# First transfers in waves from two queues, the latent products moved ahead in the setup, and a new timetable of parts, in a macaron block with sparse attention

## The chip, the cores and the metric

One core of a Trainium2 chip runs the whole kernel. The metric is the device time of one execution in microseconds (us); lower is better. TensorE is called PE here, VectorE DVE, ScalarE ACT, GpSimd POOL and SyncE SP, as in the profile.

## The reference

The input x is 2 sequences of 1024 tokens with 128 features, in float32. Three layers follow one another, each with a layer norm ahead of it and a residual sum behind it:

```
x = x + 0.5 * ffn(norm(x));  x = x + attn(norm(x));  x = x + 0.5 * ffn(norm(x))
ffn(x)  = (silu(x Wg^T) * (x Wu^T)) Wd^T      # 128 -> 384 -> 128, weights int32 / 127
attn(x): c_kv = x W_dkv (32), kr = x W_kr (32), c_q = x W_dq (64)
  I[t,s] = sum_h w_h relu(q_i[t,h] . k_i[s])   # 4 index heads of 64
  idx[t] = the 96 highest of I[t,:], the last 64 positions always among them, none of the future
  keys and values of the chosen 96 rows; 8 heads of 64 + 32 with rotated part pope(softplus(.))
  softmax over the 96, weighted sum of the values, times W_out
```

Since the last 64 positions are always chosen, 32 rows a token remain to be picked by value.

## The kernel before

**Tiles.** The 2048 tokens are 16 tiles of 128, eight a sequence (tile n; n // 8 is the sequence). All of x lies in `xs`. The attention of a tile goes in four duos d of 32 tokens, since a token has its own 32 picked keys.

**Parts.** Each engine runs a list of parts. For a tile: `stat1`, `norm1`, `gate1`, `act1`, `hid1`, `sum1` are the first feed-forward layer; `statm`, `normm`, `proj` the norm and projections of the attention; `index0` to `index3` the scores I, `pick0` to `pick3` on DVE the 32 highest of them, eight at a time (`MAX`, `MAX_INDEX`, `MATCH_REPLACE`), after which a `STREAM_TRANSPOSE` writes the row numbers to `idxT`; `query`, `rope0/1`, `queryT0/1`, `krow`, `keysT`, `cwin` the queries and the local keys. For each duo: `key` (DVE rotates the gathered keys in `gath`, PE transposes them, ACT copies them), `score`, `weigh`, `turn`, `value`. Then `mix` (output product and residual), and `norm2`, `gate2`, `act2`, `hid2`, `sum2` for the second feed-forward layer. One-time parts are `ffn_w` (feed-forward weights scaled and transposed), `latent` (transposes of the latent weights), `products` (40 small products of them, eight heads), `fold` (the query weight made of them), and `angles`, `sines`, `trig` (the tables of cosines).

**Order.** Nothing is scheduled at run time. `TIMETABLE` gives each part of each tile on each engine a place in a row of places, and `run_parts` emits the engine's instructions in that order; an engine executes them in order and waits at each for its semaphores. So a wait holds up all that stands behind it on its engine.

**Gathers.** POOL issues 376 indirect DMAs, 8 a duo (L583), which fetch the picked rows from `key_table` in HBM to `gath`, tile after tile. It waits for `idxT` of the tile, for the tile's rows in the table, and, since `gath` has four slots (`RING`), for the last `value` of tile n-4. Some duos of tiles 0 to 2 and 8 to 11 (`hot`) are not gathered but picked out by products on PE.

**First transfers.** SP issues tile 0 of x, the gate and down weights, the five projection weights, then the remaining 15 tiles in eight DMAs. ACT issues twelve DMAs before its first computation: `delta`, the up weight, the identity (part of `cst`), the rest of `cst` (masks and cosines, 596 KB), `iw_b`, and six latent weights.

## Time and profile before

| | us |
|---|---|
| median of 3 runs | 660.66 (657.44 to 661.26) |
| profiled execution, its own time | 661.67 |
| its span, first to last instruction | 659.9 |
| PE / DVE / ACT / POOL busy | 498.4 / 494.1 / 435.5 / 368.5 |
| mean granted clock of TensorE | 0.847 of full speed |

The span is the time between the first and the last instruction; 1.8 us lie around it. A busy time counts the time in which at least one instruction of the engine was running; the DMAs that an engine issues are not counted. The granted clock is the share of the full 2.4 GHz that TensorE was given; it goes back and forth between full and half speed.

### The profile page before, as it was taken

How to read it: one execution, taken by the hardware profiler on the slowest of the kernel's cores; microseconds unless marked ns; L12 is line 12 of the kernel's file. 1: busy time of each engine (PE TensorE's matmuls, PEld its weight loads, DVE VectorE, ACT ScalarE, POOL GpSimd, SP SyncE). 2: the span in 40 equal slices, each digit the busy share in tenths (PEclk: the TensorE clock that was granted, in tenths of full speed). 3: DMA queues.
4: the chain of work that ended last, by engine and by line, in shares of the span. 5: the costliest groups of instructions: out<-in, count | busy, mean ns of one | idle time of the engine just before them, and what ended most of it. 6: DMA issues, size and time to landing. Idle time of an engine off the chain costs nothing. (4 is left out here: it accounts for less than half of the span.)

```text
span 659.9 us, 18504 instructions
## 1 busy us (share of the span) xinstructions
PE 498.4 (76%) x6864; PEld 366.0 (55%) x6864; DVE 494.1 (75%) x1639; ACT 435.5 (66%) x1370; POOL 368.5 (56%) x380
## 2 busy tenths in 40 slices
PE   2886768687769697787888878888878589678863
PEld 1565537465456473565666647566565375456653
DVE  3248799998886959878688978897986966864442
ACT  3347657867757485687878676848667387486761
POOL 0000177777777777777724170777777777337700
PEclk9976878996958679797979798989987789678986
DMA  9011223111111111131304012211111111001100
GB/s 176 17 35 49 69 49 92 28 30 27 29 32 27 27 31 29 28 65 34 93 16 148 7 28 75 94 28 33 27 32 26 29 32 33 16 15 32 29 8 8
DMA packets 32808, 27.83 MB, mean 42 GB/s; under 512 B 16592, under 2 KB 22352, under 8 KB 32720
## 3 DMA queue, kind: packets, MB, share of 16 engines
q0 software_dynamic: 12032, 12.34, 9.4%
q1 hardware_dynamic: 18336, 12.80, 7.3%
q10 hardware_dynamic: 2352, 1.51, 1.1%
q8 instruction: 55, 0.90, 0.6%
q14 instruction: 33, 0.27, 0.1%
HBM read 24.93 MB, written 1.69 MB: 40 GB/s over the span
## 5 line engine op out<-in xcount | busy, mean ns | idle before, releaser
L583 POOL DMA_INDIRECT gath<-key_table,idxT x376 | 368.3, 980 | 257.4 <-issue 146.5
L1230 PE MATMUL ps_i<-kiT,qiT 128*128 128x512 f32 (+5 forms) x192 | 75.0, 511 | 11.7 <-ACT kiT L685 7.6
L780 ACT ACTIVATE pr<-sm,nmx 128x208 f32<-128x208 f32 x128 | 58.9, 462 | 25.5 <-DVE nmx L1088 24.8
L789 ACT ACTIVATE pr<-pr,rden 128x208 f32<-128x208 f32 x128 | 52.6, 459 | 17.9 <-DVE rden L1098 17.5
L1283 PE MATMUL ps_tk<-cst,gath 128*128 128x128 f32 x256 | 50.4, 331 | 11.3 <-ACT kT L761 10.5
L743 ACT COPY qT<-ps_i 64x256 f32<-64x256 f32 x128 | 46.7, 365 | 17.2 <-PE ps_i L1255 16.0
L1230 PEld LDWEIGHTS ps_i<-kiT,qiT 128*128 128x128 f32 x192 | 32.1, 201 | 41.8 <-ACT pos_s L702 17.5
L1316 PE MATMUL ps_ss<-keysT,qT 64*128 64x80 f32 x256 | 33.5, 341 | 21.5 <-DVE oT L1106 20.1
L702 ACT ACTIVATE pos_s<-ps_i 128x512 f32<-128x512 f32 (+5 forms) x96 | 41.6, 453 | 11.6 <-PE ps_i L1230 10.9
L1333 PE MATMUL ps_tp<-cst,pr 128*128 128x128 f32 x128 | 39.1, 326 | 12.9 <-ACT pr L789 12.7
L761 ACT COPY kT<-ps_tk 128x512 f32<-128x512 f32 x64 | 37.3, 583 | 16.8 <-PE ps_ss L1321 11.6
L1088 DVE CUSTOM_DVE_ANT_0 sm<-ps_ss,cst 128x208 f32<-128x208 f32 x128 | 42.3, 368 | 7.9 <-PE ps_ss L1321 7.8
L936 DVE SCALAR_TENSOR_TENSOR isc<-pos_s,iw_b,isc 128x512 f32<-128x512 f32 (+5 forms) x72 | 41.3, 574 | 6.7 <-ACT pos_s L702 2.7
L1283 PEld LDWEIGHTS ps_tk<-cst,gath 128*128 128x128 f32 x256 | 36.3, 170 | 18.1 <-issue 16.3
L1356 PE MATMUL ps_ss<-prTw,c_win 80*32 80x32 f32 x1024 | 27.1, 209 | 24.5 <-DVE nmx L1088 18.6
L1202 PE MATMUL ps_f<-wdT,hid 128*128 128x128 f32 x192 | 37.3, 345 | 10.9 <-DVE hid L888 10.6
L970 DVE MAX8 top<-isc 128x8 f32<-128x96 f32 (+7 forms) x64 | 44.0, 688 | 0.2
L972 DVE FIND_INDEX8 idx<-top,isc 128x8 uint32<-128x96 f32 (+7 forms) x64 | 44.1, 689 | 0.0
L1316 PEld LDWEIGHTS ps_ss<-keysT,qT 64*128 64x128 f32 x256 | 23.6, 217 | 36.5 <-issue 33.7
L1356 PEld LDWEIGHTS ps_ss<-prTw,c_win 80*32 80x32 f32 x1024 | 20.3, 116 | 41.3 <-issue 28.6
L1202 PEld LDWEIGHTS ps_f<-wdT,hid 128*128 128x128 f32 x192 | 32.3, 247 | 17.6 <-DVE hid L888 15.2
L879 DVE SCALAR_TENSOR_TENSOR f_sig<-ps_f,f_ln 128x384 f32<-128x384 f32 x32 | 17.6, 550 | 30.6 <-ACT f_ln L660 30.5
(155 smaller groups left out, 1245.8 us busy)
## 6 DMA issues: line engine op xcount, KB each, us to landing
...
gath<-key_table,idxT POOLq DMA_INDIRECT x376, 2.5
...
out<-xs SPq DMA_DIRECT2D x64, 16.0 KB
cst<-in_shape_constants ACTq DMA_DIRECT2D x1, 596.0 KB, 4.9
...
```

What stands on the lines that cost most here:

```text
L583: pool.indirect_dma_start(gath[:, n % RING, slot(g), :], None, table[0:(n + 1) * P, :], bass.IndirectOffsetOnAxis(ap=idxT[:, n % RING, g:g ...
L743: last = nc.scalar.copy(qT[par * KD:(par + 1) * KD, r, v, :, :, e, :], src[:, par])
L780: last = nc.scalar.activation(pr[:, k % 2, q, :], sm[:, k % 2, q, :], ACT.Exp, bias=nmx[:, k % 2, q:q + 1], scale=-1.0, accum_out=den[:, k ...
L789: last = nc.scalar.activation(pr[:, k % 2, q, :], pr[:, k % 2, q, :], ACT.Copy, scale=rden[:, k % 2, q:q + 1])
L970: nc.vector.max(top8[:, e], isc[:, 0:w]).then_inc(R["top"], 1)
L972: last = nc.vector.max_index(idx[:, n % 2, e], top8[:, e], isc[:, 0:w]).then_inc(R["topi"], 1)
L1088: last = nc.vector.tensor_tensor_reduce(sm[:, k % 2, q, :], ps_s[q][:, 0:SW], m, -SCALE, 3.0e38, ALU.add, ALU.min, nmx[:, k % 2, q:q + 1])
L1202: last = nc.tensor.matmul(ps_f2[:, HID:512], hid[:, c, :], wdT[:, c, :], start=(c == 0), stop=(c == HC - 1))
L1230: nc.tensor.matmul(ps_i[1 - e][:, 0:w], qiT[:, h, :], kiT[:, b, a:a + w], start=True, stop=True).then_inc(R["iscore"], 1)
L1283: last = nc.tensor.transpose(ps_tk[:, g * P:(g + 1) * P], pair, ident)
L1316: nc.tensor.matmul(ps_s[q][:, SC:SW], qT[half, r, 1, d].rearrange("k g e f -> k (g e f)"), keysT[half, r, a:a + WIN], start=True, stop=True)
L1356: last = nc.tensor.matmul(ps_s[q][g * DC:(g + 1) * DC, OUT:OUT + GROUP * NH], keys, weights, start=(part == 0), stop=(part == 1), skip_gro ...
```

## The change

Three things. First, **the first transfers**: ACT issues three DMAs (identity, up weight, `delta`) in place of twelve. The other nine move to SP's queue, which now works in waves: tile 0, gate, down and projection weights; then a wait for the down weight; then tiles 1 and 2 of x, the six latent weights, the rest of `cst` and `iw_b`; then a wait for these two; then the remaining 13 tiles. Second, **the setup**: on PE `products` comes right behind `latent`, ahead of `hid1` of tile 0, and `normm` and `proj` of tile 0 come behind `gate1` of tile 1. On DVE `norm1` of tile 0 comes ahead of `ffn_w`. Third, **the timetable**: almost every place is new. Its numbers were found with a model of the kernel in which TensorE's clock varies.

```diff
-        "norm1": [(1, 6, 15, 22, 35, 55, 79, 144, 176, 213, 243, 286, 317, 354, 391, 426)],
+        "norm1": [(1, 5, 11, 24, 35, 79, 113, 152, 191, 215, 248, 283, 320, 367, 404, 431)],
...
-        x_in = [sem("x_first_in"), sem("x_rest_in")]
+        x_in = [sem("x_first_in"), sem("x_next_in"), sem("x_rest_in")]
...
@@ in SP's block, behind the projection weights
+            sp.wait_ge(ffn_w_in[2], 16)
+            for g in range(GROUP):
+                sp.dma_start(stripe(xs[:, 1:3, :], g), of_stripe(x[0, P:3 * P, :], g)).then_inc(x_in[1], 16)
+            for src, dst in ((w_uq, wuq_s[:, :]), (w_uk, wuk_s[:, :]), (w_uv, wuv_s[:, :]), (w_dq, wdq_s[:, :]),
+                             (w_out.rearrange("(c p) d -> p c d", p=P), wout_s[:, :, :]),
+                             (w_qr.rearrange("q (h r) -> q h r", r=DR), wq64[:, :, DC:KD])):
+                sp.dma_start(dst, src).then_inc(lat_w_in, 16)
+            sp.dma_start(cst[:, P:C_END], consts[:, P:C_END]).then_inc(cst_in, 16)
+            sp.dma_start(iw_b[:, :], iw.rearrange("(a d) -> a d", a=1).partition_broadcast(P)).then_inc(cst_in, 16)
+            sp.wait_ge(cst_in, 32)
             for b in range(BATCH):
-                lo = 1 if b == 0 else 0
+                lo = 3 if b == 0 else 0
                 for g in range(GROUP):
                     sp.dma_start(stripe(xs[:, b * TPB + lo:(b + 1) * TPB, :], g),
-                                 of_stripe(x[b, lo * P:, :], g)).then_inc(x_in[1], 16)
+                                 of_stripe(x[b, lo * P:, :], g)).then_inc(x_in[2], 16)
...
@@ in ACT's block
+            act.dma_start(ident, consts[:, 0:P]).then_inc(ident_in, 16)
+            act.dma_start(wu_i[:, :, :], w_up.rearrange("(c p) d -> p c d", p=P)).then_inc(ffn_w_in[1], 16)
             act.dma_start(delta[:, 0, :], raw_delta.rearrange("(a d) -> a d", a=1).partition_broadcast(P)).then_inc(delta_in, 16)
-            act.dma_start(wu_i[:, :, :], w_up.rearrange("(c p) d -> p c d", p=P)).then_inc(ffn_w_in[1], 16)
-            act.dma_start(ident, consts[:, 0:P]).then_inc(ident_in, 16)
-            act.dma_start(cst[:, P:C_END], consts[:, P:C_END]).then_inc(cst_in, 16)
...
@@ in DVE's stat1
-                dve.wait_ge(x_in[min(n, 1)], 16 * GROUP * (1 if n == 0 else 2))
+                dve.wait_ge(x_in[0 if n == 0 else 1 if n < 3 else 2], 16 * GROUP * (1 if n < 3 else 2))
```

**The start on PE**, behind the transposes of `latent` (the last of them is the first row), before the change (L1202 is `hid1`, L1155 and L1158 are `products`):

```order
L1147 MATMUL ps_ss<-cst,early 64x128
L1202 MATMUL ps_f<-wdT,hid 128x128 x3
L1155 MATMUL ps_tk<-early 64x32
L1158 MATMUL ps_ss<-early 32x128 x4
L1155 MATMUL ps_tp<-early 64x32
L1158 MATMUL ps_ss<-early 32x128 x4
```

After, the same lines are L1206, L1159 and L1162; L1188 is `norm1` of tile 1 and, with `xnm`, `normm` of tile 0, L1169 is `fold`:

```order
L1151 MATMUL ps_ss<-cst,early 64x128
L1159 MATMUL ps_tk<-early 64x32
L1162 MATMUL ps_ss<-early 32x128 x4
L1159 MATMUL ps_tp<-early 64x32
L1162 MATMUL ps_ss<-early 32x128 x4
```

And, further down in the same list after the change, the end of `products` and what follows it:

```order
L1162 MATMUL ps_ss<-early 32x128 x4
L1188 MATMUL ps_f<-cst,xn 128x128
L1206 MATMUL ps_f<-wdT,hid 128x128 x3
L1169 MATMUL ps_tk<-wq,wdqT 128x512
L1200 MATMUL ps_f<-xnT,wgT 128x128 x3
L1200 MATMUL ps_f<-xnT,wuT 128x128 x3
L1188 MATMUL ps_i<-cst,xnm 128x4x32
L1217 MATMUL ps_i<-xnTm,wiq 128x8x4x4 x2
```

The product `hid1` of tile 0 moved behind all 40 products, and `normm` of tile 0 (`xnm`) behind `gate1` of tile 1.

**The indices of tile 15 on DVE.** Before, from the third set of eight picks but one on (L970 to L977 are the picks, L1036 to L1041 `key` of duo 3 of tile 14, L1000 to L1017 `rope0`):

```order
L970 MAX top<-isc 128x8
L972 MAX_INDEX idx<-top,isc 128x8
L977 MATCH_REPLACE isc<-top,isc 128x960
L868 TENSOR_SCALAR xn<-xs,mv,rstd 128x128
L1088 ISA sm,nmx<-ps_ss,cst 128x208
L1088 ISA nmx 128x1
L1088 ISA sm,nmx<-ps_ss,cst 128x208
L1088 ISA nmx 128x1
L1036 TENSOR_TENSOR g_rot<-gath,trig 128x8x32
L1037 TENSOR_TENSOR g_rot<-gath,trig 128x8x16
L1038 TENSOR_TENSOR g_rot<-gath,trig 128x8x16
L1041 TENSOR_TENSOR gath<-g_rot 128x8x32
```

Thirteen rows later in the same list, the last two sets of picks and the row numbers:

```order
L970 MAX top<-isc 128x8
L972 MAX_INDEX idx<-top,isc 128x8
L977 MATCH_REPLACE isc<-top,isc 128x960
L1106 COPY oT<-ps_ss 128x2x8x4
L970 MAX top<-isc 128x8
L972 MAX_INDEX idx<-top,isc 128x8
L990 STREAM_TRANSPOSE idxT<-idx 128x32
L992 TENSOR_SCALAR idxT<-idxT 128x32
```

After, the same picks (L974 to L981; L1040 is the first row of `key` of duo 1 of tile 14):

```order
L974 MAX top<-isc 128x8
L976 MAX_INDEX idx<-top,isc 128x8
L981 MATCH_REPLACE isc<-top,isc 128x960
L1115 TENSOR_TENSOR xs<-ps_f,xs 128x128
L862 BN_STATS stats<-xs 128x6
L864 BN_AGGR mv<-stats 128x2
L974 MAX top<-isc 128x8
L976 MAX_INDEX idx<-top,isc 128x8
L981 MATCH_REPLACE isc<-top,isc 128x960
L872 TENSOR_SCALAR xn<-xs,mv,rstd 128x128
L974 MAX top<-isc 128x8
```

One row (`MAX_INDEX`) lies between these and the row numbers:

```order
L994 STREAM_TRANSPOSE idxT<-idx 128x32
L996 TENSOR_SCALAR idxT<-idxT 128x32
L1092 ISA sm,nmx<-ps_ss,cst 128x208
L1092 ISA nmx 128x1
L1092 ISA sm,nmx<-ps_ss,cst 128x208
L1092 ISA nmx 128x1
L1040 TENSOR_TENSOR g_rot<-gath,trig 128x8x32
```

Of the picks of tile 15 the last three now stand behind one another with four small rows between them, ahead of `key` of duos 1 to 3 of tile 14; before, that of duo 3 and both `rope` parts stood among them, and duos 1 and 2 ahead of them.

## Rows read from the trace of the kernel before

**Rows 1.** Windows; columns: us, PE, PEld, DVE, ACT, POOL busy, clock, DMA share, GB/s.

```profile
0.00:10.00 10.00, 0.00 (x0) 0.00 (x0) 1.71 (x8) 2.26 (x5) 0.20 (x4) 1.00 0.72 176
...
300.00:400.00 100.00, 79.91 (x1175) 61.56 (x1176) 82.25 (x308) 75.09 (x245) 49.56 (x52) 0.86 0.19 53
...
500.00:600.00 100.00, 78.15 (x1098) 53.50 (x1097) 73.74 (x219) 63.51 (x195) 62.56 (x65) 0.80 0.13 25
...
600.00:660.00 60.00, 39.51 (x794) 30.15 (x792) 22.65 (x90) 32.83 (x98) 20.04 (x21) 0.83 0.09 18
```

**Rows 2.** DMA issues: queue, kind, count, KB each, us to landing.

```profile
cst<-in_shape_constants ACTq DMA_DIRECT2D x1, 596.0 KB, 4.9
...
wg_i<-in_L_ffn_w_gate SPq DMA_DIRECT2D x1, 192.0 KB, 7.9
...
xs<-in_L_attn_x SPq DMA_DIRECT2D x4, 16.0 KB, 2.7
...
wq<-in_L_attn_W_qr ACTq DMA_DIRECT2D x1, 64.0 KB, 10.8
```

**Rows 3.** Timeline of the start: start us, duration us, engine, line, operation, [idle before].

```profile
2.21 0.46 ACTq L594 DMA_DIRECT2D cst<-in_shape_constants  x1
...
7.49 5.82 SPq L522 DMA_DIRECT2D xs<-in_L_attn_x  x8
...
10.46 0.36 DVE L820 TENSOR_SCALAR early<-wg_i 128x384 f32<-128x384 int32 x1 [0.27 <-DMA wg_i<-in_L_ffn_w_gate]
...
12.25 0.44 DVE L848 TENSOR_TENSOR trt<-cst,delta 128x272 f32<-128x272 f32 x1
...
15.09 0.29 DVE L855 TENSOR_SCALAR trig<-trig 128x272 f32<-128x272 f32 x1
...
18.20 0.37 PE L1144 MATMUL ps_ss<-cst,early 64*128 64x64 f32 x1
...
22.30 1.65 PE L1202 MATMUL ps_f<-wdT,hid 128*128 128x128 f32 x6 [1.08 <-DVE hid L888]
...
23.88 0.42 PE L1155 MATMUL ps_tk<-early 64*64 64x32 f32 x2
...
31.30 0.47 PE L1184 MATMUL ps_f<-cst,xn 128*128 128x128 f32 x1
...
32.87 2.07 PE L1165 MATMUL ps_tk<-wq,wdqT 64*128 64x512 f32 x2 [0.89 <-ACT wvo L632]
...
37.59 0.95 PE L1213 MATMUL ps_i<-xnTm,wiq 128*128 128x128 f32 x4
```

**Rows 4.** Timeline of POOL: its first gather, and the one behind its last gap.

```profile
78.28 1.16 POOL L583 DMA_INDIRECT gath<-key_table,idxT  x1 [77.84 <-DVE idxT L988]
...
586.31 0.94 POOL L583 DMA_INDIRECT gath<-key_table,idxT  x1 [17.98 <-issue]
```

**Rows 5.** Timeline of DVE: keys of tile 14, indices and last keys of tile 15.

```profile
572.01 0.42 DVE L1036 TENSOR_TENSOR g_rot<-gath,trig 128x256 f32<-128x256 f32 x1
...
585.39 0.18 DVE L992 TENSOR_SCALAR idxT<-idxT 128x32 uint32<-128x32 uint32 x1
...
627.78 0.43 DVE L1036 TENSOR_TENSOR g_rot<-gath,trig 128x256 f32<-128x256 f32 x1 [2.06 <-DMA gath<-key_table,idxT]
```

**Rows 6.** Timeline of PE: first transposes of `turn` of duos 0, 1, 3 of tile 15, the last product.

```profile
626.27 0.33 PE L1333 MATMUL ps_tp<-cst,pr 128*128 128x128 f32 x1
...
631.81 0.33 PE L1333 MATMUL ps_tp<-cst,pr 128*128 128x128 f32 x1 [1.56 <-ACT pr L789]
...
641.72 0.33 PE L1333 MATMUL ps_tp<-cst,pr 128*128 128x128 f32 x1
...
654.68 1.65 PE L1202 MATMUL ps_f<-wdT,hid 128*128 128x128 f32 x6 [4.02 <-DVE hid L888]
```

**Rows 7.** Waits: of the whole span, then of 600:660; us in total, times, longest.

```profile
DVE g_rot L1036 <- DMA gath<-key_table,idxT: 14.6, 10, 3.8
...
DVE g_rot L1036 <- DMA gath<-key_table,idxT: 4.3, 3, 2.1
```

More of the change, by code:

```diff
@@ L129 @@
-        "products": [(5,)],
-        "normm": [(7, 24, 40, 59, 90, 113, 149, 179, 209, 244, 285, 323, 348, 389, 422, 464)],
-        "fold": [(8,)],
-        "proj": [(10, 27, 42, 61, 92, 122, 153, 187, 224, 255, 288, 325, 362, 395, 431, 466)],
[4 rows of a table removed]
-        "query": [(16, 32, 50, 77, 102, 136, 164, 201, 237, 273, 300, 337, 370, 411, 445, 490)],
-        "keysT": [(18, 33, 51, 73, 109, 132, 167, 199, 240, 272, 298, 335, 371, 410, 441, 482)],
-        "cwin": [(20, 36, 53, 83, 116, 142, 181, 218, 251, 279, 316, 353, 390, 425, 458, 489)],
@@ L155 @@
-        "value": [(68, 104, 135, 165, 202, 235, 267, 304, 340, 376, 413, 448, 478, 504, 525, 544),
[3 rows of a table removed]
-        "mix": [(105, 163, 198, 230, 258, 301, 334, 377, 405, 444, 465, 483, 508, 524, 543, 557)],
[3 rows of a table removed]
+        "products": [(4,)],
+        "hid1": [(6, 12, 25, 37, 64, 97, 130, 161, 200, 225, 262, 304, 332, 377, 411, 444)],
+        "fold": [(7,)],
+        "normm": [(9, 23, 43, 62, 85, 110, 139, 177, 212, 254, 285, 310, 347, 384, 417, 457)],
+        "proj": [(10, 26, 46, 65, 88, 116, 154, 181, 220, 256, 287, 322, 360, 394, 429, 461)],
[4 rows of a table added]
@@ L163 @@
+        "key": [(39, 76, 108, 133, 163, 199, 241, 271, 305, 348, 378, 410, 448, 477, 503, 525),
[3 rows of a table added]
+        "score": [(42, 87, 117, 148, 184, 218, 250, 286, 327, 356, 395, 428, 465, 494, 517, 538),
[3 rows of a table added]
+        "turn": [(55, 99, 122, 164, 192, 224, 258, 297, 336, 374, 412, 438, 476, 502, 523, 544),
[3 rows of a table added]
+        "value": [(57, 101, 131, 167, 202, 230, 264, 301, 339, 376, 415, 442, 481, 504, 526, 545),
[3 rows of a table added]
+        "mix": [(134, 166, 201, 227, 265, 307, 334, 379, 414, 449, 478, 490, 507, 524, 543, 557)],
[3 rows of a table added]
     },
@@ L164 @@
     "ACT": {
-        "stat1": [(0, 7, 9, 11, 25, 40, 59, 86, 139, 173, 209, 247, 277, 328, 360, 413)],
+        "stat1": [(0, 6, 8, 11, 20, 35, 74, 138, 149, 191, 253, 259, 292, 332, 361, 445)],
         "sines": [(1,)],
         "ffn_w": [(2,)],
[3 rows of a table removed]
-        "latent": [(6,)],
-        "statm": [(8, 30, 35, 63, 85, 113, 121, 188, 226, 260, 292, 339, 373, 419, 448, 490)],
-        "products": [(10,)],
-        "normm": [(12, 33, 52, 73, 107, 131, 171, 205, 236, 275, 319, 361, 388, 435, 466, 512)],
@@ L196 @@
-        "weigh": [(75, 112, 146, 182, 216, 256, 294, 331, 370, 408, 452, 485, 514, 545, 570, 590),
[3 rows of a table removed]
-        "turn": [(83, 116, 152, 187, 224, 261, 296, 340, 374, 417, 453, 489, 521, 550, 572, 591),
[3 rows of a table removed]
-        "mix": [(133, 192, 228, 264, 295, 341, 376, 420, 456, 496, 515, 534, 559, 575, 594, 606)],
[3 rows of a table removed]
+        "norm1": [(3, 10, 19, 34, 48, 95, 135, 174, 219, 242, 280, 330, 360, 408, 448, 476)],
+        "gate1": [(4, 14, 26, 39, 57, 99, 143, 178, 221, 248, 284, 336, 364, 412, 450, 484)],
+        "latent": [(5,)],
@@ new lines @@
+        "act1": [(7, 16, 31, 44, 72, 111, 147, 180, 224, 250, 289, 338, 367, 416, 453, 487)],
+        "products": [(9,)],
+        "statm": [(12, 25, 36, 56, 86, 124, 154, 196, 230, 256, 300, 343, 383, 422, 458, 497)],
+        "fold": [(13,)],
+        "normm": [(15, 33, 54, 79, 102, 129, 161, 202, 244, 286, 318, 347, 387, 425, 461, 503)],
+        "proj": [(17, 37, 58, 81, 105, 136, 177, 208, 255, 290, 321, 362, 401, 438, 475, 509)],
+        "krow": [(18, 38, 59, 82, 106, 137, 190, 218, 258, 291, 331, 363, 406, 446, 483, 511)],
[4 rows of a table added]
@@ L209 @@
     "DVE": {
-        "stat1": [(0, 7, 11, 14, 23, 43, 63, 94, 153, 188, 225, 266, 296, 351, 387, 439)],
+        "stat1": [(0, 5, 8, 11, 18, 39, 72, 143, 151, 189, 257, 271, 305, 346, 388, 463)],
         "angles": [(1,)],
-        "ffn_w": [(2,)],
-        "norm1": [(3, 10, 13, 21, 40, 62, 93, 134, 187, 220, 264, 295, 347, 385, 436, 472)],
+        "norm1": [(2, 7, 10, 17, 38, 71, 140, 150, 188, 249, 270, 304, 340, 387, 456, 493)],
+        "ffn_w": [(3,)],
         "trig": [(4,)],
[3 rows of a table removed]
-        "statm": [(9, 29, 36, 67, 92, 117, 132, 202, 241, 277, 311, 364, 398, 449, 480, 525)],
@@ L259 @@
+        "spread": [(1, 3, 5, 15, 19, 21, 23)],
+        "store": [(9, 12, 13, 16, 18, 24, 26, 28, 30, 32, 33, 34, 35, 36, 37, 38)],
     },
```

67 lines of the change are left out of this document (29 added, 38 removed), and 135 rows, old and new, of the table TIMETABLE.

## Prediction

> **What bounds the kernel now.** I read the stretches first [rows 1]. From 300 to 400 us TensorE is busy 79.9%, VectorE 82.3%, ScalarE 75.1%; from 500 to 600 us 78.2%, 73.7% and 63.5%. No engine is full and none is free: each works through its list in order, and the time lost is that of waits between the lists. The two ends are looser. In the first 10 us nothing but transfers moves (DMA share 0.72, 176 GB/s, TensorE 0.00), and in the last 60 us TensorE is busy 39.5 us, 66%. Then the start, one row at a time [rows 3]: the gate weight reaches VectorE at 10.46, the transposes of `latent` begin at 18.20, `hid1` of tile 0 at 22.30, `products` at 23.88, `fold` at 32.87 and `proj` of tile 0 at 37.59. Last the gathers, since the page's own chain of waits is POOL's: the first starts at 78.28 and POOL then idles 17.98 us ahead of tile 15's first, at 586.31 [rows 4], whose row numbers were ready at 585.39 [rows 5]. Is POOL the bound, then? Its last gather lands for the `key` of VectorE at 627.78 [rows 5], and at 626.27 TensorE is only turning duo 0 of tile 15 [rows 6]. So the other engines arrive with four duos still to do when the last keys do. POOL is late by a little, and the rest is as late as POOL.
>
> **The first transfers.** The gate weight takes 7.9 us to land [rows 2], although 16 KB of x take 2.7. What lies between is 596 KB of `cst`, issued on the other queue at 2.21 and landed 4.9 us later, at 7.1 [rows 2, 3]. After the change the first wave holds 712 KB up to the down weight (x 64, identity 64, three weights of 192, `delta` 8). At the 176 GB/s of the first window that is 4.0 us; with 0.7 us to the first issue and 2.7 us for a small landing it is there at 7.4 us. Before, the gate weight came at 10.46 and the down weight behind it. On VectorE the statistics, the angles and `norm1` of tile 0 now come ahead of the weights, about 2 us of small rows that also start earlier, because ScalarE issues three DMAs before its first work and not twelve. I take the start of `ffn_w` at 7.5, 3 us earlier (1 if x of tile 0 is slow, 3.8 if nothing is in the way). All that follows up to `latent` is the same chain (10.46 to 18.20, 7.7 us), so TensorE is ready for `latent` at 15.2.
>
> The latent weights are now issued behind the wait for the down weight: four DMAs of x and six weights, at 0.73 us each (eight took 5.82 [rows 3]) 7.3 us, so the last at 14.7 at the most; it lands 2.7 to 10.8 us later, both bounds from [rows 2]. The 10.8 was measured with 1.8 MB in flight, and this wave has 672 KB to the last of these weights, so I take the near end and less issue time: 15.5 us. Then `latent` starts at 15.5, 2.7 us earlier than before.
>
> The Trainium skill (DMA: Bandwidth & Descriptors, section Queues, rings and completion order) says that an engine takes turns between queues packet by packet. That fits the slow gate weight: a row of `cst` is 4768 bytes, a row of the weight 512, so a turn each gives the weight a tenth. The same page (Issuing engines are not separate DMA queues) says that a second issuing engine saves only issue time, which speaks against emptying ScalarE's list: nine issues at some 0.5 us would be all it is worth. By that rule the start would gain only if ScalarE's first work is late. The row (7.9 us against 2.7) sides with the order of the transfers, not with who issues them.
>
> **The setup.** `latent` is 3.0 us, the copy of its result 0.8, `products` 7.42 (23.88 to 31.30 [rows 3]). So `products` runs from 19.3 to 26.7, `norm1` of tile 1 and `hid1` of tile 0 (0.5 and 1.65 us) to 28.9, and `fold` starts there and not at 32.87: 4 us earlier. What used to be ahead of `products`, the sigmoid chain of tile 0, hides beneath it now. Behind `fold` (2.07) come `gate1` of tile 1 (2.9 us) and only then `normm` of tile 0, whose copy on ScalarE stands behind the three functions of `gate1` (1.6 us). `proj` of tile 0 then starts at about 28.9 + 2.1 + 2.9 + 0.4 + 1.6 = 35.9, 1.7 us earlier than 37.59. `hid1` of tile 1 comes sooner behind it than before, so tile 1 keeps a little more. **Start: 2 us gained**, between 4 and -1.
>
> The cover has a price if it goes. `trig` stands on VectorE ahead of `act1` of tile 0, and waits for all of `cst`, now issued tenth and later in its wave, at about 13 to 15. With 4.9 us to land it is there at 18 to 20, `trig` takes 3.1 us (12.25 to 15.38 [rows 3]) and the sigmoid chain 2.3, so `hid` is ready at 23.5 to 25.5, against 27.2 when TensorE asks. Cover: 2 to 4 us. The last 13 tiles of x are issued only behind it, 5.8 us of issues, and land at 27 to 33; `stat1` of tile 3, which waits for them all, stands ahead of `sum1` of tile 0, due at 28.9. That can cost 0 to 4 us; I take 0, and the -1 above comes from here.
>
> **Tile 15 and the tail.** Before, `key` of duo 3 of tile 14 (572.01) stands among tile 15's picks; by the order shown it goes behind them, with duos 1 and 2 and both `rope` parts. Three keys of 1.3 us, 3 us of `rope` and some softmax rows make 7 to 14 us of VectorE's work that no longer lies ahead of the row numbers of tile 15. POOL's idle 17.98 us shrinks by as much. What is late next? Not POOL: TensorE and the softmax chain. The `turn`s of tile 15 come 5.5 us apart from duo 0 to 1 and 5.0 a duo from 1 to 3 (631.81 to 641.72) [rows 6], so the late keys cost 0.5 us there; VectorE waited 4.3 us for gathers in these 60 us [rows 7]. The value lies between 0.5 and 4.3; with the list of TensorE behind the last `key` longer by some softmax rows, which fill its idle places, I take **2 us**. The 18 us from the last `turn` to the end are one chain of one tile and stay.
>
> **The middle.** Of VectorE's 14.6 us of waits for gathers [rows 7] 10.3 lie earlier; gathers that start 2 us sooner take perhaps 1 of them. The rest of the new order adds and removes no work. It can only change the waits, and the trace of before doesn't show the new ones. The bound: the busy share of TensorE moves between 78.2% and 79.9% from stretch to stretch with orders of one kind [rows 1], and one point of share over the 540 us between start and tail is 7 us, to either side. TensorE does the same rows at a granted clock of 0.86 in one stretch and 0.80 in another, which is part of that. Since the picks of tiles 9, 10 and 15 stand earlier by several us of VectorE's work, I lean to the good side and take **3 us**, from -7 to 7.
>
> **The sum** is 2 + 2 + 1 + 3 = 8 us from 661.67, 653.7 for an execution like the profiled one. That one was 1.0 above the median of the runs, so the median becomes 652.7; I say 653. About 1%, 6.6 us, is what a measurement of this kernel can tell from no change.
>
> **Rivals.** *A: POOL was the bound* (15 in 100). Then closing the idle 17.98 us moves the end by 14, and the start by 2 more: 660.7 - 14 - 2 - 1 = 643.7. For it: the page's chain of waits runs through POOL's gathers up to the last of them. Against it: four duos left at 627. *B: the gains are swallowed* (27). TensorE's list has the same work, waits come back elsewhere, and of the start only 1 us reaches the end: 660. For it: the middle is as tight before as after, and the start's gain shrinks from 4 to 1.7 within 5 us. *C: slower* (13). One mechanism: the waves come too late. If `cst` lands at 24 rather than 19, `act1` of tile 0 waits for `trig`, `hid1` of tile 0 comes 3 us late on TensorE, and the last x, landing at 37, holds `sum1` of tile 0 for 8 us more; it decides from the point where `cst` lands after 21. Less the 4 us by which the setup is ahead, that is 4 lost; with the middle at its bad end (7) and the tail as forecast, 660.7 + 4 + 7 - 2 = 669.7. The forecast has 45.
>
> **How the numbers follow.** The forecast's own range is 647 to 659. Down to 643 it takes in A, up to 664 all of B and the nearer part of C; outside lie some 2 in 10. Faster by over 1% is below 654.1: all of A and 8 in 10 of the forecast's cases, about 0.5. Slower by over 1% is above 667.3, most of C: 0.1. Between them 0.4.
>
> **What the next profile would show.** The start: `ffn_w` on VectorE near 7.5, `latent` near 15.5, `products` ending near 27, `proj` of tile 0 near 36; `ffn_w` at 9 or later would say that the queue was not the reason. `stat1` of tile 3 without a wait of more than 1 us. The first gather at about 76. POOL's idle time ahead of tile 15 under 8 us, and `turn`s of tile 15 some 5 us apart. If TensorE's share from 100 to 600 us leaves 77 to 81%, or its clock 0.80 to 0.90, the term of the middle is wrong, and with it most likely the prediction.

## The result, and the profile after

The changed kernel takes 640.95 us (median of 4 runs, 639.87 to 642.75); the kernel before, on the same chip, 659.05 (4 runs, 657.03 to 661.26). The ratio is 0.9727, 95% interval 0.9682 to 0.9772: 18.1 us faster, where 8 were forecast and 643 was the low end of the range. The profiled execution took 642.75 us with a span of 640.9, 19.0 below the 659.9 of before, at the same mean clock (0.846, before 0.847).

The stretches of the changed kernel, with columns as in [rows 1], to which all but the second row answer (from 100 to 200 TensorE was busy 77.76 us in the kernel before):

```profile
0.00:10.00 10.00, 2.15 (x9) 1.78 (x9) 3.17 (x15) 5.63 (x10) 0.20 (x4) 1.00 0.47 129
...
100.00:200.00 100.00, 75.17 (x988) 53.22 (x985) 83.82 (x271) 68.51 (x219) 76.22 (x79) 0.81 0.16 40
...
300.00:400.00 100.00, 81.75 (x1325) 63.79 (x1323) 86.16 (x316) 77.47 (x252) 50.06 (x50) 0.90 0.22 63
500.00:600.00 100.00, 77.17 (x1315) 57.33 (x1313) 75.46 (x236) 67.51 (x210) 68.95 (x72) 0.85 0.13 29
600.00:641.00 41.00, 26.16 (x437) 20.56 (x436) 10.95 (x44) 17.53 (x54) 0.00 (x0) 0.67 0.03 7
```

VectorE is 3.9 points busier from 300 to 400, ScalarE 4.0 points from 500 to 600, and GpSimd has nothing left behind 600, where it had 20.04 us. The start: DMA issues of its first 40 us, with KB and us to landing, then its timeline, against [rows 2, 3]:

```profile
cst<-in_shape_constants SPq DMA_DIRECT2D x1, 596.0 KB, 4.3
...
wg_i<-in_L_ffn_w_gate SPq DMA_DIRECT2D x1, 192.0 KB, 2.8
...
wq<-in_L_attn_W_qr SPq DMA_DIRECT2D x1, 64.0 KB, 3.4
...
iw_b<-in_L_attn_idx_w SPq DMA_DIRECT2D x1, 2.0 KB, 4.8
```

```profile
6.42 0.35 DVE L824 TENSOR_SCALAR early<-wg_i 128x384 f32<-128x384 int32 x1
...
14.15 0.37 PE L1148 MATMUL ps_ss<-cst,early 64*128 64x64 f32 x1
...
16.56 3.73 SPq L533 DMA_DIRECT2D xs<-in_L_attn_x  x8
16.64 0.44 DVE L852 TENSOR_TENSOR trt<-cst,delta 128x272 f32<-128x272 f32 x1 [8.65 <-DMA iw_b<-in_L_attn_idx_w]
17.96 0.42 PE L1159 MATMUL ps_tk<-early 64*64 64x32 f32 x2 [0.83 <-ACT wdqT L620]
...
24.45 0.42 PE L1159 MATMUL ps_tp<-early 64*64 64x32 f32 x2
...
27.07 2.07 PE L1169 MATMUL ps_tk<-wq,wdqT 64*128 64x512 f32 x2
...
33.93 1.19 PE L1217 MATMUL ps_i<-xnTm,wiq 128*128 128x128 f32 x4 [1.72 <-ACT xnTm L653]
```

The gate weight lands in 2.8 us and not 7.9, the last latent weight in 3.4 and not 10.8. But the weight was not alone in being late. Ahead of `ffn_w` VectorE computes the angles from `delta`, and these wait for ScalarE's first computation. That row of VectorE in the kernel before, then ScalarE's first computation in the changed one:

```profile
9.22 0.18 DVE L826 TENSOR_SCALAR delta<-delta 128x16 f32<-128x16 f32 x1 [2.42 <-ACT delta L604]
```

```profile
4.69 0.22 ACT L608 ACTIVATE delta<-delta 128x16 f32<-128x16 f32 x1 [1.20 <-DMA delta<-in_L_attn_raw_delta]
```

So VectorE had waited 2.42 us for ScalarE, which computed nothing before its twelve DMAs were issued (at 7.65), and then only 0.27 us for the gate weight [rows 3]. The earlier weight alone would have moved `ffn_w` by some 0.3 us (estimate, from that 0.27); it took both, the shorter list of DMAs on ScalarE and the earlier landing, to move it by 4.0. `fold` starts 5.8 us earlier than at 32.87 and `proj` of tile 0 3.7 us earlier than at 37.59. GpSimd's first gather, the first of tile 11 and the first of tile 15 (start, duration, idle time before), against [rows 4]:

```profile
73.02 1.08 POOL L594 DMA_INDIRECT gath<-key_table,idxT  x1 [72.57 <-DVE idxT L992]
...
395.67 1.10 POOL L594 DMA_INDIRECT gath<-key_table,idxT  x1 [30.03 <-DMA key_table<-rows]
...
553.31 1.04 POOL L594 DMA_INDIRECT gath<-key_table,idxT  x1 [0.30 <-issue]
```

In the kernel before these three stand at 78.28, 413.00 and 586.31. Tile 15 begins 33 us earlier and without a gap. Its row numbers, first and last key on VectorE, against [rows 5]; then on TensorE `turn` of its duos 0, 1 and 3 and the last product, against [rows 6]; then the waits of the whole span, against [rows 7]:

```profile
550.09 0.43 DVE L996 TENSOR_SCALAR idxT<-idxT 128x32 uint32<-128x32 uint32 x1
...
564.75 0.43 DVE L1040 TENSOR_TENSOR g_rot<-gath,trig 128x256 f32<-128x256 f32 x1
...
595.07 0.43 DVE L1040 TENSOR_TENSOR g_rot<-gath,trig 128x256 f32<-128x256 f32 x1
```

```profile
606.84 0.33 PE L1337 MATMUL ps_tp<-cst,pr 128*128 128x128 f32 x1
...
608.95 0.33 PE L1337 MATMUL ps_tp<-cst,pr 128*128 128x128 f32 x1 [0.27 <-ACT pr L793]
...
619.37 0.42 PE L1337 MATMUL ps_tp<-cst,pr 128*128 128x128 f32 x1
...
635.77 1.65 PE L1206 MATMUL ps_f<-wdT,hid 128*128 128x128 f32 x6 [4.02 <-DVE hid L892]
```

```profile
DVE g_rot L1040 <- DMA gath<-key_table,idxT: 7.2, 5, 3.7
```

The last gather ends at 593.66 (before 626.18). Behind it lie 47.2 us, where 33.7 lay before: of the 32.5 us by which the gathers end earlier, 13.5 are given back to a longer tail.

### The profile page after: what moved, and what is told of

Same layout as the page of the kernel before. It is cut to its first block, busy times and chain, and to the rows that moved or that the text cites. A ratio compares the mean times of both kernels' runs of the same rounds, so it can differ in the third digit from the quotient of the medians.

```text
span 640.9 us, 18508 instructions
## 1 busy us (share of the span) xinstructions
PE 486.9 (76%) x6864; PEld 360.7 (56%) x6864; DVE 493.2 (77%) x1639; ACT 431.8 (67%) x1370; POOL 368.6 (58%) x380
## 4 chain that ended last, share of the span: by engine, by line
PE 20%; DVE 17%; ACT 6%; issue 5%; POOL 3%; DMA 0%; DVEq 0%; ACTq 0%
PE ps_f L1200 3%; PE ps_i L1234 3%; POOL gath L594 3%; DVE idx L976 3%; PE ps_f L1375 2%; DVE top L974 2%; DVE isc L981 2%; PE ps_ss L1320 1%; PE ps_f L1206 1%; PE ps_ss L1325 1%; DVE isc L940 1%; DVE sm L1092 1%; PE ps_tk L1287 1%; PE ps_ss L1360 1%; ACT pr L784 1%
## 5 line engine op out<-in xcount | busy, mean ns | idle before, releaser
L594 POOL DMA_INDIRECT gath<-key_table,idxT x376 | 368.4, 980 | 224.8 <-issue 121.6
L1234 PE MATMUL ps_i<-kiT,qiT 128*128 128x512 f32 (+5 forms) x192 | 72.4, 500 | 5.0 <-ACT pos_s L706 2.0
L1092 DVE CUSTOM_DVE_ANT_0 sm<-ps_ss,cst 128x208 f32<-128x208 f32 x128 | 42.5, 369 | 15.3 <-PE ps_ss L1325 14.6
L1287 PE MATMUL ps_tk<-cst,gath 128*128 128x128 f32 x256 | 42.7, 293 | 14.7 <-ACT kT L765 9.4
L1206 PE MATMUL ps_f<-wdT,hid 128*128 128x128 f32 x192 | 37.5, 345 | 11.1 <-DVE hid L892 10.8
L1337 PE MATMUL ps_tp<-cst,pr 128*128 128x128 f32 x128 | 37.8, 317 | 10.4 <-ACT pr L793 10.4
L1287 PEld LDWEIGHTS ps_tk<-cst,gath 128*128 128x128 f32 x256 | 30.4, 149 | 25.1 <-issue 17.6
L974 DVE MAX8 top<-isc 128x8 f32<-128x96 f32 (+7 forms) x64 | 44.2, 690 | 0.2
L1259 PE MATMUL ps_i<-cst,qrow 128*128 128x128 f32 x128 | 27.2, 352 | 21.7 <-DVE qrow L1021 18.8
L1206 PEld LDWEIGHTS ps_f<-wdT,hid 128*128 128x128 f32 x192 | 31.7, 242 | 16.9 <-DVE hid L892 14.2
L1200 PE MATMUL ps_f<-xnT,wgT 128*128 128x128 f32 x192 | 37.5, 345 | 3.7 <-ACT xnT L653 3.5
```

The costliest lines, as they stand in the source:

```text
L594: pool.indirect_dma_start(gath[:, n % RING, slot(g), :], None, table[0:(n + 1) * P, :], bass.IndirectOffsetOnAxis(ap=idxT[:, n % RING, g:g ...
L974: nc.vector.max(top8[:, e], isc[:, 0:w]).then_inc(R["top"], 1)
L1092: last = nc.vector.tensor_tensor_reduce(sm[:, k % 2, q, :], ps_s[q][:, 0:SW], m, -SCALE, 3.0e38, ALU.add, ALU.min, nmx[:, k % 2, q:q + 1])
L1200: last = nc.tensor.matmul(dst[:, c * P:(c + 1) * P], w[:, c, :], xnT[k][:, :], start=True, stop=True)
L1206: last = nc.tensor.matmul(ps_f2[:, HID:512], hid[:, c, :], wdT[:, c, :], start=(c == 0), stop=(c == HC - 1))
L1234: nc.tensor.matmul(ps_i[1 - e][:, 0:w], qiT[:, h, :], kiT[:, b, a:a + w], start=True, stop=True).then_inc(R["iscore"], 1)
```

## Experiments

Medians are device microseconds, ratios are against the kernel before on the same chip, with their 95% interval. Over the chips used, the medians of the kernel before lie between 659.05 and 661.81, and single runs of it scatter by some 2.5 us. The gain of one experiment over another can be taken from the medians or from the ratios; where the two disagree, both are given, and the truth is known no better than that. In the expectations, theory S says that the transfers carry the start by themselves and O that they need the new order; L says that the lists of all engines set the time and G that GpSimd's gathers do.

### Which part of the change carries the gain

**The transfers and the order apart.** `e1_transfers` has the new transfers with the old `TIMETABLE`, `e2_table` the reverse.

```diff
 e1_transfers, against the changed kernel (every row of TIMETABLE alike)
-        "norm1": [(1, 5, 11, 24, 35, 79, 113, 152, 191, 215, 248, 283, 320, 367, 404, 431)],
+        "norm1": [(1, 6, 15, 22, 35, 55, 79, 144, 176, 213, 243, 286, 317, 354, 391, 426)],
 e2_table: the same two lines the other way, in the kernel before
```

> The changed transfers with the timetable of before, setup order included. If the transfers alone carry the start (theory S), the first work moves up by 3.5 to 4 us and most of the 5.3 us by which the first gather moved shows: about 655 where before gives 660. If the transfers help only with the new setup order (theory O), the sigmoid chain of tile 0, which stands ahead of the products in the old list and behind the cosine tables on VectorE, now waits for the constants that land near 16.5 us: hid1 of tile 0 stays near 22 us and the time is 658 to 660.

> The transfers of before with the new timetable and setup order. If the gains of the start and of the lists simply add, it loses what the transfers gave, 4 to 6 us against the changed kernel: 645 to 647. If the new timetable needs the early start, more is lost: 650.

Measured: 659.62, ratio 0.9985 (0.9954 to 1.0015), and 645.54, ratio 0.9763 (0.9712 to 0.9813). Both fell where they were expected, the first where theory O had it. By themselves the transfers are worth nothing that these runs can tell; behind the new order they are worth 4.6 us by the medians (645.54 to 640.95, two chips) and 2.4 by the ratios, whose intervals overlap. The timeline of `e1_transfers` shows why:

```profile
6.17 0.35 DVE L824 TENSOR_SCALAR early<-wg_i 128x384 f32<-128x384 int32 x1
...
21.91 1.65 PE L1206 MATMUL ps_f<-wdT,hid 128*128 128x128 f32 x6 [5.66 <-DVE hid L892]
23.49 0.42 PE L1159 MATMUL ps_tk<-early 64*64 64x32 f32 x2
```

The weights are there 4.3 us earlier, but in the old order TensorE's `hid1` of tile 0 stands ahead of `products`, and its sigmoid chain stands behind `trig`, which now waits for the constants. TensorE idles 5.66 us, and `products` starts at 23.49, before at 23.88 [rows 3].

**Seams.** These kernels have the changed kernel's transfers, and its order for all parts that start before a given time in its trace; the parts left over follow in the old order.

```diff
 DVE's "pick0" in h285; up to tile 7 the places are the changed kernel's, from tile 8 on the old ones
-        "pick0": [(28, 53, 77, 102, 124, 162, 202, 234, 289, 326, 356, 403, 440, 480, 526, 557)],
+        "pick0": [(28, 53, 77, 102, 124, 162, 202, 234, 287, 331, 363, 404, 444, 486, 524, 569)],
```

> The changed transfers and the new order of the first parts (all that starts before 30 us), then the order of before. If the gain of the start reaches the end whole, 5 us off before: 655. If the old lists swallow it, as the prediction's rival B has it, 658 to 660.

> The changed kernel's order on every engine for all that starts before 190 us, then all that is left in the order of before (changed transfers throughout). Theory L: the new lists gain in every stretch; at 190 us the changed kernel is about 9 us ahead of before, and the rest of the old order gains nothing more: 650 to 653, plus whatever the seam costs. Theory G (the gain is POOL's closed gaps at tiles 9, 10, 11 and 15, all behind 300 us): no more than the start's 3.5 us, 656.

> The same with the seam at 380 us, where the changed kernel is about 15 us ahead of before. Theory L: 645. Theory G: the gaps ahead of tiles 9 and 10 are closed by then, that ahead of tile 15 is not, 648 to 650. If the gain of the last stretch (6 us at 585 us, 3 of them given back in the tail) is real, 3 us more than the changed kernel: 644.

> The new transfers and the new order of parts for all that starts before 285 us, the old order behind that. The seams at 190 and 380 us gave 657.0 and 648.9. Theory L (the new lists do their work piece by piece, gain spread over 190 to 380): about 653, halfway. Theory G (the gain lies in the one place at 280 to 345 us, where the new order closes GpSimd's two idle stretches ahead of tiles 9 and 10): still 656 to 658 here, since this seam lies ahead of them.

> The new transfers and order for all that starts before 470 us, the old order behind that, tile 15's late row numbers and GpSimd's 18 us of idle time ahead of tile 15 included. If the time is set by when tile 11's gathers begin (395.7 us in the changed kernel), 641 to 644. If the last third's own order is worth the 8 us that the seam at 380 us left, 647 to 650.

Measured, with the profiled execution's first gathers of tiles 11 and 15 and its span:

| new order up to | median | ratio (95%) | tile 11 | tile 15 | span |
|---|---|---|---|---|---|
| none, `e1_transfers` | 659.62 | 0.9985 (0.9954 to 1.0015) | 410.0 | 582.6 | 655.9 |
| 30 us, `e3_setup` | 656.53 | 0.9954 (0.991 to 0.9998) | 405.3 | 578.4 | 651.5 |
| 190 us, `h190` | 657.01 | 0.9947 (0.9912 to 0.9983) | 403.7 | 576.2 | 653.3 |
| 285 us, `h285` | 652.29 | 0.9887 (0.9855 to 0.9919) | 403.1 | 576.3 | 649.3 |
| 380 us, `h380` | 648.91 | 0.9851 (0.9778 to 0.9924) | 396.9 | 569.4 | 642.6 |
| 470 us, `h470` | 647.94 | 0.9775 (0.9738 to 0.9812) | 394.6 | 569.3 | 646.4 |
| the changed kernel | 640.95 | 0.9727 (0.9682 to 0.9772) | 395.7 | 553.3 | 640.9 |

The start, transfers included, is worth 3 to 4 us, the stretch from 30 to 190 nothing, from 190 to 380 us 8 by the medians and 6 by the ratios. What lies behind 380 is worth 8 by both. How these 8 divide at 470 is not settled: 1 and 7 by the medians, 5 and 3 by the ratios; against `e11_half_head` below, which was run on the chip of `h470` and has the changed kernel's order to its end, the last part is 5. A seam may cost something itself, and most steps have an error of 3 to 5 us. Of the theories neither had all: `e3_setup` lies between its two, `h190` gained nothing over the start, as G had it and against L; `h285` came out halfway, as L had it; `h380` is where G put it, and `h470` where a last third worth its own price should be.

**The last stretch alone.** `b380` is the kernel before, its transfers too, with the new order only behind some 395 us.

```diff
 DVE's "pick0" in b380: old up to tile 11, new from tile 12 on
-        "pick0": [(30, 52, 74, 103, 135, 168, 201, 240, 287, 331, 363, 404, 444, 486, 524, 569)],
+        "pick0": [(30, 52, 74, 103, 135, 168, 201, 240, 287, 331, 363, 404, 440, 480, 526, 557)],
```

> The kernel before up to about 395 us (its transfers, its order), and the new order only behind that, tile 15's earlier row numbers and turns included. If the last third of the new order is worth its 8 us by itself, 652 to 653; if it can be kept only by cores that come to it with the earlier part's lead in hand (a list that waits for what isn't ready yet), 658 or more.

Measured: 657.9, ratio 0.9957 (0.9923 to 0.9991), 2 to 3 us, where the same stretch gave 8 behind `h380`. The difference of some 5 us has an error nearly as large. GpSimd came to tile 11 at 407.97 there, 12 us later than in the changed kernel, and had no gap of over 4 us from there to its end at 605.9. That the last stretch is worth less when the gathers come to it late is suggested by this and not shown; it made me look at GpSimd.

### Gathers or lists

**GpSimd's gap closed in the old lists.** `e6_picks15` moves the four picks of tile 15 on VectorE right behind `index3`.

```diff
 DVE, tile 15's place in the rows (the parts between now follow the picks)
-        "pick0": 569   "pick1": 573   "pick2": 583   "pick3": 585
+        "pick0": 568   "pick1": 569   "pick2": 570   "pick3": 571
```

> Before, with nothing changed but VectorE's list: the four sets of picks of tile 15 stand right behind index3 of tile 15, ahead of the key of duo 3 of tile 14 and of both rope parts of tile 15. Its row numbers come some 10 us earlier and POOL's idle 18 us ahead of tile 15 shrinks to about 8. If POOL was the bound (rival A, theory G), the time falls by 6 to 10 us, to about 652. If the lists of the other engines are (theory L), by 0 to 2: 658 to 660.

Measured: 667.22, ratio 1.0089 (1.0058 to 1.0119), slower by 6 to 7 us, which neither theory had, although the gathers of tile 15 start 10 us earlier. Its gap, its largest wait of TensorE, and its stretch from 560 to 600 (the profiled execution was the slowest of seven, 671.91):

```profile
575.85 0.94 POOL L583 DMA_INDIRECT gath<-key_table,idxT  x1 [8.89 <-issue]
```

```profile
PE ps_ss L1356 <- DVE nmx L1088: 30.4, 16, 15.2
```

```profile
560.00:600.00 40.00, 19.24 (x287) 14.14 (x276) 25.10 (x66) 18.25 (x56) 23.79 (x26) 0.68 0.10 22
```

TensorE waits 15.2 us in one piece for a softmax row behind the picks, and is busy 19.24 us of 40; in the kernel before it is 29.18, in the changed one 33.94. So this move alone doesn't show what the gap is worth: it puts another wait in its place. In the new order the picks come earlier too, with other work for TensorE and ScalarE beside them.

**The gap put back into the new order, and another one.** GpSimd is held ahead of tile 15 in `e4_hold15` and ahead of tile 9 in `e5_hold9`.

```diff
 e4_hold15
-                    pool.wait_ge(R["value"], ND * (n - RING) + ND)
+                    pool.wait_ge(R["value"], ND * (n - RING) + ND + (3 if n == TILES - 1 else 0))
 e5_hold9, behind that line
+                if n == TPB + 1:
+                    pool.wait_ge(R["topi"], 4 * (n + 1) + 4)
```

> The changed kernel with POOL held ahead of tile 15 until duo 2 of tile 12 has its values (564.2 us in the changed kernel's trace, where the gathers started at 553.3): a gap of 11 us is put back. Theory G: 8 to 11 us slower, 650. Theory L, with 47 us between the last gather and the end in the changed kernel against 34 before: 0 to 2 us slower, 641 to 643.

> The changed kernel with POOL held ahead of tile 9 until the row numbers of tile 10 are there (344 us in place of 329.4): a gap of 15 us is put back as before had it, and tile 10's gathers start 10 us late. Theory G: the time rises by several us, 645 or more. Theory L: the keys of tile 9 are taken up at 360 us only, 20 us behind their gathers, so nothing changes: 641.

Measured: 652.74, ratio 0.9898 (0.9836 to 0.9961), and 639.32, ratio 0.9668 (0.9604 to 0.9732). With a gap of 13.3 us tile 15's gathers start 10.4 us later, and that costs 11 to 12 us (8.7 between the profiled executions); a gap of 16.3 us ahead of tile 9 costs nothing. The first is what G had, the second what L had. First GpSimd's gap and VectorE's waits for gathers in `e4_hold15`, then the gaps ahead of tiles 9 and 11 in `e5_hold9`:

```profile
563.70 0.94 POOL L594 DMA_INDIRECT gath<-key_table,idxT  x1 [13.32 <-PE ps_ss L1360]
```

```profile
DVE g_rot L1040 <- DMA gath<-key_table,idxT: 20.3, 5, 11.4
```

```profile
344.42 1.44 POOL L596 DMA_INDIRECT gath<-key_table,idxT  x1 [16.25 <-DVE idx L978]
...
394.97 0.97 POOL L596 DMA_INDIRECT gath<-key_table,idxT  x1 [19.92 <-DMA key_table<-rows]
```

In `e5_hold9` tile 11 starts at 394.97 all the same, since it waits for its own key row. What GpSimd loses ahead of tile 11 it gets back there.

**Half the gathers.** Both kernels with GpSimd issuing only every second gather; the other slots of `gath` hold 0.5, which GpSimd writes once at the start in some 7 us. Half of the gathered rows are left out of the computation.

```diff
-                for g in [g for d in indirect(n) for g in range(2 * GROUP * d, 2 * GROUP * (d + 1))]:
+                for g in [g for d in indirect(n) for g in range(2 * GROUP * d, 2 * GROUP * (d + 1)) if g % 2 == 0]:
...
-                    dve.wait_ge(gathered[r][d], 16 * 2 * GROUP * times)
+                    dve.wait_ge(gathered[r][d], 16 * GROUP * times)
```

> The kernel before, with GpSimd issuing only the even four of every eight gathers; the odd slots hold 0.5, written once at the start. Half of the gathered rows are left out of the computation. GpSimd's turns through the gathers halve to some 20 us a tile. Theory L (the lists of VectorE, TensorE and ScalarE set the time, the gathers only where they end): at most 5 us faster, 655 to 660. Theory G (the gathers' rate, with the idle stretches between tiles, sets it): faster by 10 us or more, 650 or less.

> The changed kernel with the same edit: only the even four of every eight gathers are issued, half of the gathered rows are left out of the computation. Theory L: 636 to 641, and 15 to 18 us below the kernel before with the same edit. Theory G: the two kernels with half the gathers stand within 10 us of each other.

Measured: 649.81, ratio 0.9836 (0.9807 to 0.9865), and 632.44, ratio 0.957 (0.9534 to 0.9606). GpSimd's busy time falls from 368 to 193 us and VectorE waits for no gather any more, yet the kernels gain only 10.5 and 8.5 us (10 by the ratio), and they stay 17.4 apart. So nearly the whole difference between the two kernels is there without a wait for gathers: the lists carry it. Full gathers hold the end some 10 us later than half of them do, in both kernels. The level of each run missed theory L: the kernel before gained 10.5 where L allowed 5, as G had it, and the changed one stands 4 us below L's range; the 17.4 between them is L's. GpSimd at tile 15 in `e7_half_before`:

```profile
577.16 0.94 POOL L584 DMA_INDIRECT gath<-key_table,idxT  x1 [37.21 <-issue]
```

That is 9.2 us earlier than in the kernel before, and the span is 9.7 us shorter (650.2). From this row to the end it is 73.0 us, in the kernel before 73.6, although the half turn of tile 15 takes 20 us less. So the gain is made ahead of tile 15, and in the old order the end doesn't wait for the gathers of tile 15, as far as one execution of each shows (the same stretch varies by 4 us between kernels below): the lists behind its row numbers are as long.

**Which gathers.** Every second gather left out in tiles 11 to 15 (`e10_half_tail`) or 1 to 10 (`e11_half_head`) alone, and GpSimd held ahead of tile 11 (`e9_hold11`), all in the changed kernel.

```diff
 e10_half_tail (e11_half_head: n < TPB + 3)
-                for g in [... range(2 * GROUP * d, 2 * GROUP * (d + 1))]:
+                for g in [... range(2 * GROUP * d, 2 * GROUP * (d + 1)) if g % 2 == 0 or not (n >= TPB + 3)]:
 e9_hold11
+                if n == TPB + 3:
+                    pool.wait_ge(table_in[(n + 1) % RING], 16 * ((n + 1) // RING + 1))
```

> The changed kernel with only the even four of every eight gathers issued in tiles 11 to 15, all of them before. Half of the gathered rows of these five tiles are left out of the computation. If GpSimd's turn there stands ahead of the lists by the 8.5 us that half the gathers in all tiles gave, 632 to 634; if those 8.5 us came from tiles 1 to 10, 639 to 641.

> The other half of that: only the even four of every eight gathers in tiles 1 to 10, all of them behind. Half of the gathered rows of those tiles are left out of the computation. If the gathers ahead of tile 11 play no part in the time, 639 to 642, with tile 11's first gather still at 394 to 397 us; if they do, 632 to 635 and tile 11's gathers start earlier.

> The changed kernel with GpSimd held ahead of tile 11's gathers until tile 12's key rows have landed too, some 12 us later (407 instead of 395.7 us). If GpSimd's turn through tiles 11 to 15 is the bound, it comes 12 us later everywhere behind that: 651 to 654. If the lists of the other engines are the bound there, a rise of 3 us or less: 641 to 644.

Measured: 633.53, ratio 0.9562 (0.95 to 0.9624); 642.92, ratio 0.971 (0.9672 to 0.9749); 653.38, ratio 0.9869 (0.9828 to 0.991). The first gather of tile 11 in `e9_hold11`:

```profile
407.61 0.94 POOL L596 DMA_INDIRECT gath<-key_table,idxT  x1 [42.14 <-DMA key_table<-rows]
```

11.9 us later there, and 12.4 us later at the end by the medians, 9.4 by the ratios, 8.7 between the profiled executions. `e11_half_head` came out 1 us above its range with tile 11 at 394.0, the other two inside theirs. So from tile 11 on GpSimd's turn is the bound of the changed kernel, and most of a delay there reaches the end; ahead of tile 11 it isn't. It is the bound by little: half the gathers from tile 11 on gain 7 us (11 by the ratios), and half of all of them hardly more (8.5, by the ratios 10), so behind that the lists are the bound. From the first gather of tile 11 to the end it is 245.2 us in the changed kernel, 244.0 in `b380`, 244.5 in `e5_hold9` and 242.0 in `e9_hold11`. In the kernels with the old last stretch the end follows the point where tile 15's row numbers are ready and its first gather starts: 73.6 us in the kernel before, 73.0 to 73.3 in four kernels of the table (`e1_transfers`, `e3_setup`, `h285`, `h380`) and 77 in `h190` and `h470`; by `e7_half_before` that is the length of the lists and not of the gathers. The lists set when both these first gathers can start, and so the gain comes from the lists; behind tile 11 the gathers pass most of it on.

### What holds tile 11, and a faster kernel

Then why does tile 11 start at 395.7? Its last row numbers are ready at 386.9 (L996), and VectorE's `krow` has its key row ready at 368.4 us. But the row is stored by a DMA of SyncE's list, and there it stands behind the part `spread` of tile 10, which copies that tile's picks for the `hot` products and waits until VectorE has made the masks of tile 9. VectorE's and SyncE's timelines in the changed kernel, then SyncE's in the kernel before:

```profile
368.12 0.29 DVE L925 TENSOR_TENSOR krow<-k_rot 128x32 f32<-128x32 f32 x2
...
386.86 0.18 DVE L996 TENSOR_SCALAR idxT<-idxT 128x32 uint32<-128x32 uint32 x1
...
387.52 1.42 DVE L1077 TENSOR_SCALAR hot<-early,cst 128x1024 bf16<-128x1024 uint32 x2
```

```profile
389.01 0.37 SPq L577 DMA_DIRECT2D early<-picks_scratch  x1
389.49 0.44 SPq L541 DMA_DIRECT2D key_table<-rows  x1
```

```profile
406.37 0.37 SPq L566 DMA_DIRECT2D early<-picks_scratch  x1
406.85 0.83 SPq L530 DMA_DIRECT2D key_table<-rows  x1
```

The row waits 21 us in a queue, in both. `e12_row11_after` and `e13_row11_before` exchange the two places.

```diff
 SP, e12_row11_after (e13_row11_before: the same two numbers)
-        "krow": [(0, 2, 4, 6, 7, 8, 10, 11, 14, 17, 20, 22, 25, 27, 29, 31)],
-        "spread": [(1, 3, 5, 15, 19, 21, 23)],
+        "krow": [(0, 2, 4, 6, 7, 8, 10, 11, 14, 17, 20, 21, 25, 27, 29, 31)],
+        "spread": [(1, 3, 5, 15, 19, 22, 23)],
```

> The changed kernel with two neighbours of SyncE's list exchanged, so that tile 11's key row goes to memory ahead of the picks of tile 10 that wait for VectorE. The row then goes at about 369 us, and the gathers of tile 11 wait only for their row numbers (386.8 us): they begin at about 388 instead of 395.7. If GpSimd's turn from there is the bound, the kernel ends 8 us earlier, 633 to 635, about where half the gathers of tiles 11 to 15 put it; if the lists behind are as late, 639 to 641.

> The same exchange in the kernel before: tile 11's gathers begin at about 401 instead of 413 us. There tile 15's gathers wait for their row numbers, which come from the lists at 585 us, 17 us after GpSimd has nothing left to do, so an earlier turn is lost in that wait: 657 to 661. If GpSimd's turn were the bound there too, 648 to 650.

Measured: 634.4 (6 runs, 633.32 to 637.18), ratio 0.9627 (0.9578 to 0.9677), and 658.56, ratio 0.9992 (0.9957 to 1.0026). SyncE and GpSimd in `e12_row11_after`, then GpSimd at tiles 11, 12 and 15 in `e13_row11_before`:

```profile
367.76 0.33 SPq L541 DMA_DIRECT2D key_table<-rows  x1
...
386.53 1.31 POOL L594 DMA_INDIRECT gath<-key_table,idxT  x1 [19.27 <-DVE idxT L996]
```

```profile
399.95 0.94 POOL L583 DMA_INDIRECT gath<-key_table,idxT  x1 [5.14 <-issue]
439.18 0.94 POOL L583 DMA_INDIRECT gath<-key_table,idxT  x1 [8.00 <-issue]
580.87 0.94 POOL L583 DMA_INDIRECT gath<-key_table,idxT  x1 [17.91 <-issue]
```

Two numbers exchanged give 6.6 us in the new order (640.95 to 634.40, on two chips, and by the ratios too, whose intervals just don't overlap), where tile 11's gathers start 9.1 us earlier: as ahead, most of it reaches the end, here 247.8 us behind that gather. In the old order they give nothing that can be told from no change (1 us or less): of the 13 us by which tile 11's gathers start earlier, GpSimd waits 8.0 ahead of tile 12, and tile 15's start 5.4 us earlier. Both kernels came out as expected. `e12_row11_after` is faster than both kernels of this case.

## Why the prediction was wrong, step by step

**The direction** came out as told: the start is earlier, the gap ahead of tile 15 is gone, the kernel is faster. What failed are two terms of the sum, the last tile's and the middle's, and both through one sentence of the first paragraph: "POOL is late by a little, and the rest is as late as POOL".

- **The start: right, a little small.** I had `ffn_w` at 7.5, `latent` at 15.5, `fold` at 28.9, `proj` of tile 0 at 35.9; measured 6.4, 14.2, 27.1 and 33.9. The term of 2 us measured 3.5 (`e3_setup` against the kernel before on its chip, 660.0 to 656.53, or 3.0 by the ratio, with an interval from 0 to 6). `ffn_w` and `latent` came a little earlier than the best that I had allowed. The Trainium skill (DMA: Bandwidth & Descriptors, Queues, rings and completion order) has queues take turns packet by packet. The trace fits that and doesn't show the turns themselves: the same 192 KB took 7.9 us beside the constants and 2.8 without them. Where I sided with the order of the transfers and not with who issues them, I was half right, since VectorE's wait of 2.42 us was for ScalarE. The constants landed at 15.4 (11.08 + 4.3), and `trig`, which also waits for the 2 KB of `iw_b` behind them, started at 16.6, not at 18 to 20. So the price of the waves (rival C) was never near: `hid` is ready at 22.6, and TensorE asks for it at 25.7.
- **The cover was in the order, not in the transfers.** That the sigmoid chain of tile 0 hides beneath `products` I had right, and `e1_transfers` shows its price: without it the whole start is gone. I had counted both edits into one term and so didn't say that one alone gives nothing.
- **Waits for gathers, 1 us: not a term.** They fell from 14.6 to 7.2 us. But `e4_hold15` and `e9_hold11` have 20.3 and 21.8 with a GpSimd that is late, and `e2_table` 12.7 at 645.5: the sum of these waits doesn't follow the time.
- **The middle, 3 us: too small.** From 30 to 470 us the seams give 9 us by the medians (`e3_setup` to `h470`) and 12 by the ratios, none of it from 30 to 190: outside the bound of 7 that I took from the spread of TensorE's busy share. That share didn't show the sign: it went from 79.9 to 81.8% from 300 to 400, from 78.2 to 77.2% from 500 to 600, and from 77.8 to 75.2% from 100 to 200. Stretch by stretch it left the 77 to 81% that I had named as the mark of a wrong term, but taken over 100 to 600 us as one stretch it is 77.9%, before 78.6%, inside it. So a busy share is a poor mark here, whichever way it is read. What the sum left out is the wait ahead of tile 11. I had read only the last of GpSimd's gaps; the kernel before has four, of 15.1, 16.0, 17.3 and 18.0 us, the third ahead of tile 11, whose gathers now start at 395.7 and not at 413.0. The row that sets it: `hot` of tile 9 on VectorE, behind which tile 11's key row goes out, ends at 388.9 and not at 406.3.
- **The last tile, 2 us: the step that failed.** It measured 7 us by the medians (`h470` against the changed kernel), 5 against `e11_half_head`, 3 by the ratios; with the middle, what lies behind 30 us gave 15 us by either count, where the sum had 2 + 1 + 3 = 6. Of the signs GpSimd's idle time under 8 us came true (0.3), the spacing of the `turn`s did not: they stand 2.1, 7.4 and 3.1 us apart, not some 5. I had seen that GpSimd's 18 us close, and asked what is late next in the *old* list: `turn`s 5.5 and 5 us apart, then the same chain. For the old lists it isn't refuted: there the lists are as long as the gathers behind tile 15's start (73.0 us in `e7_half_before`), and `e6_picks15`, which closes half the gap, loses 6 to 7 us to another wait. But the new order puts other work beside the picks (TensorE is busy 33.94 us of 40 from 560 to 600, before 29.18) and leaves more work for behind the last gather, 47 us against 34. So 33 us of earlier gathers became 19 us of earlier end, 3 to 7 of them by this last stretch. I priced a moved gap by the neighbours it had before the move.
- **Rival A, "POOL was the bound", 643.7 us,** came nearest in its number, and that is luck in part: it gave 14 us to the closed gap ahead of tile 15, where the last stretch measured 3 to 7. In its reason it is half right: of the last part of the kernel before it isn't true (an earlier tile 11 gives nothing, `e13_row11_before`; by `e7_half_before` half of tile 15's turn gives nothing), but from tile 11 on it is true of the changed kernel (`e9_hold11`, `e10_half_tail`). Rival B had the gains swallowed, which is what happens to the small edits alone: the transfers (1 us or less), the last stretch (3), the key row (1 or less). The new order as a whole keeps its gain without the transfers (`e2_table`, 14.5 us).

**What stays open.** Which of the hundreds of moved parts between 190 and 380 us give the 8 us was not tried part by part; that it is the lists and not the gathers there, `e8_half_after` and `e11_half_head` show for the stretch as a whole. Nor is it settled how the 15 us behind the start divide between the middle and the last tile. That the last stretch needs the lead of the one before it (`b380` 3 us, with the lead 8) is likely and not shown: the error of the difference is some 5 us, and `b380` has the old transfers too.
